# Cross-attention scores: the exponential's bias is computed on GpSimd instead of DVE

## The chip, the cores and the metric

The kernel runs on one core of a Trainium2 chip. The metric is the device time of one execution in microseconds, as the median of several runs. The engines are TensorE (PE, its weight loads PEld), VectorE (DVE), ScalarE (ACT), GpSimd (POOL) and SyncE (SP), which issues most transfers.

## What is computed

The reference is a decoder layer on 2 x 512 tokens of 512 channels: self-attention without a softmax, cross-attention to 2048 context rows, and a feed-forward part with eight experts. The change is in the cross-attention, whose core is this:

```python
q = _fq_sym(q, axis=-1)          # rounded to 127 steps, one step per token and head
k = _fq_sym(k, axis=-1)
v = _fq_sym(v, axis=2)
attn = jnp.einsum('bhqd,bhkd->bhqk', q, k)
attn = jax.nn.softmax(attn.astype(jnp.float32), axis=-1)
attn = _fq_unsigned(attn, axis=-1)   # rounded to 255 steps of the row's maximum
out = jnp.einsum('bhqk,bhkd->bhqd', attn, v)
```

There are 16 heads of 32 channels. Since the weights are rounded in steps of the row's maximum over 255, the kernel computes 255 exp(step x (s - max s)) as integers directly: it is an exponential of the integer scores s, with the scale `step` and the bias `-step x max s + ln 255`, each one number per token.

## The kernel before, in words

The kernel has five stages one after the other: constants, self-attention, keys and values of the context with the queries, the cross-attention scores (`cross_scores`), its output projection, and the feed-forward part. A block in each stage gives every engine a program of its own, written out by hand; the engines meet only at semaphores, and each engine takes its own instructions strictly in the order in which they are written. Between the blocks all engines wait for each other.

`cross_scores` works in 128 units. A unit n is one tile t of 128 tokens (8 of them) and one head h (16), for all 2048 keys. The helper `units` writes the first 15 units out, puts the middle into a hardware loop over t of 16 units each, and writes the last one out. Its buffers: `s_a`, two PSUM tiles for the scores of the first 1024 keys; `s_b`, a single PSUM tile for the second 1024 (so the next unit's scores wait until the exponential has read it); `tp`, a PSUM tile for transposes; `out`, the sums over keys of a token tile.

For unit n the engines do this:

- TensorE (lines L1302 to L1341): scores into `s_b`, once the exponential over the previous `s_b` is done (`eb_ok`); transposes of the previous unit's second half; scores into `s_a` for unit n + 1; the sums over keys of unit n - 2; transposes of the previous unit's first half.
- DVE (L1264 to L1297): two maxima over the banks of `s_b` (L1278); the maximum `top1` over the three partial ones (L1281); the bias (L1285), which multiplies `top1` by the negative step and adds ln 255; the maximum over the next unit's `s_a` (`max_a`, L1266); the cast of the transposed first half (L1293). At a tile's first head it copies that tile's 16 negative steps into `nstep_now` (L1274), at its second head the finished sums of the tile before (L1297).
- ACT (L1231 to L1258): the exponential over `s_b`, then over `s_a` (both L1252, each with a read of its accumulated sum), and the cast of the transposed second half (L1258). At a tile's first head it also copies sums and steps (L1235, L1245).
- GpSimd (L1223 to L1229): it waits for the output weights `wp`, which SP loads at the stage's start, and splits them into a high part (L1226) and a low part (L1228) for the stage after. Then it has nothing to do until the stage ends.

The exponential over `s_b` waits for `bias_ok`, which counts the biases. `bias`, `top1` and the partial maxima have two slots each, used by turns.

Of the kernel before, what the change touches and what calls it, by code (L numbers as in the profile page):

```python
# [6 lines left out]
F32 = mybir.dt.float32  # L7
# [6 lines left out]
ALU = mybir.AluOpType  # L14
# [4 lines left out]
P = 128  # L19
# [3 lines left out]
H, D = 16, 32  # L23
# [11 lines left out]
LN_PMAX = log(PMAX)  # L35
# [608 lines left out]
def at_least(n, first):  # L644
    return not isinstance(n, int) or n >= first
# [496 lines left out]
def cross_scores(nc, k_parts, v_int, q_int, q_step, q_nstep, o_raw, z_sum, wp_dram, bp_dram, wp, ident16):  # L1142
# [10 lines left out]
    with ExitStack() as ctx:  # L1153
        def sb(name, shape, dt):
            return ctx.enter_context(nc.sbuf_tensor(name, shape, dt))
# [4 lines left out]
        def sem(name):  # L1160
            return ctx.enter_context(nc.semaphore("cs_" + name))
# [4 lines left out]
        top1 = sb("cs_top1", [P, 2], F32)  # L1166


        step_now = sb("cs_step_now", [P, H], F32)
        nstep_now = sb("cs_nstep_now", [P, H], F32)  # L1170
        z_now = sb("cs_z_now", [P, H, 2], F32)
        bias = sb("cs_bias", [P, 2], F32)
        s_a = [psum(f"cs_s_a{i}", [P, HALF], F32) for i in range(2)]
# [6 lines left out]
        bias_ok = sem("bias_ok")  # L1180
        ea_ok = sem("ea_ok")
# [7 lines left out]
        max_ok = sem("max_ok")  # L1189
        top_ok = sem("top_ok")  # L1190
        act_tile = sem("act_tile")
        dve_tile = sem("dve_tile")
        w_in = sem("w_in")
        whi_ok = sem("whi_ok")
        wlo_ok = sem("wlo_ok")
# [1 line left out]
        UNITS = TT * H  # L1197

        def units(engine, step):


            for h in range(H - 1):
                step(0, h, h)
            with engine.Fori(0, TT - 1) as t:
                step(t, H - 1, t * H + H - 1)
                for h in range(H - 1):
                    step(t + 1, h, t * H + H + h)
            step(TT - 1, H - 1, UNITS - 1)
            for n in range(UNITS, UNITS + 2):
                step(TT, n - UNITS, n)  # L1210

        def exists(n):

            return not isinstance(n, int) or 0 <= n < UNITS
# [3 lines left out]
        @block.sync  # L1218
        def _(sp):
            sp.dma_start(w_raw, wp_dram.rearrange("(k p) n -> p k n", p=P)).then_inc(w_in, 16)  # L1220
            sp.dma_start(bias_p[:, :], bp_dram.partition_broadcast(P)).then_inc(w_in, 16)

        @block.gpsimd  # L1223
        def _(pool):
            pool.wait_ge(w_in, 32)
            nc.gpsimd.tensor_copy(w_hi[:, :, :], w_raw).then_inc(whi_ok, 1)  # L1226
            pool.wait_ge(whi_ok, 1)
            nc.gpsimd.tensor_tensor(w_lo[:, :, :], w_raw, w_hi[:, :, :].bitcast(F32), ALU.subtract).then_inc(wlo_ok, 1)  # L1228
            pool.wait_ge(wlo_ok, 1)  # L1229

        @block.scalar  # L1231
        def _(act):
# [29 lines left out]
        @block.vector  # L1262
        def _(v_):
            def max_a(u, n):  # L1264
                v_.wait_ge(sa_ok, n + 1)
                nc.vector.tensor_reduce(top[:, u, 0:1], s_a[u][:, :], AX_X, ALU.max).then_inc(max_ok, 1)  # L1266

            def step(t, h, n):
                u = h % 2
                if exists(n):  # L1270
                    if h == 0:
                        if at_least(n, H):
                            v_.wait_ge(bias_ok, n)
                        nc.vector.tensor_copy(nstep_now[:, :], q_nstep[:, t, :]).then_inc(dve_tile, 1)  # L1274
                        v_.wait_ge(dve_tile, t + 1)
                    for c in range(2):
                        v_.wait_ge(sb_ok, 2 * n + c + 1)
                        nc.vector.tensor_reduce(top[:, u, 1 + c:2 + c], s_b[:, c * 512:(c + 1) * 512], AX_X,  # L1278
                                                ALU.max).then_inc(max_ok, 1)
                    v_.wait_ge(max_ok, 3 * n + 3)  # L1280
                    nc.vector.tensor_reduce(top1[:, u:u + 1], top[:, u, :], AX_X, ALU.max).then_inc(top_ok, 1)  # L1281
                    v_.wait_ge(top_ok, n + 1)
                    if at_least(n, 2):
                        v_.wait_ge(ea_ok, n - 1)
                    nc.vector.tensor_scalar(bias[:, u:u + 1], top1[:, u:u + 1], nstep_now[:, h:h + 1], LN_PMAX,  # L1285
                                            ALU.mult, ALU.add).then_inc(bias_ok, 1)
                if exists(n + 1):
                    max_a(1 - u, n + 1)
                if at_least(n, 1) and exists(n - 1):
                    v_.wait_ge(ta_ok, n)  # L1290
                    if at_least(n, 3):
                        v_.wait_ge(av_ok, n - 2)
                    nc.vector.tensor_copy(pT[:, 1 - u, 0:HKT, :], tp[:, :, :].bitcast(I16)).then_inc(ra_ok, 1)  # L1293
                if h == 1 and at_least(n, H):

                    v_.wait_ge(av_ok, n - 1)
                    nc.vector.tensor_copy(o_raw[:, t - 1, :], out[:, :]).then_inc(out_read, 1)  # L1297

            max_a(0, 0)
            units(v_, step)  # L1300

        @block.tensor  # L1302
# [176 lines left out]
def cross_attention(nc, wq, bq, ctxT, wkv_in, bkv, wp, bp, v_raw, x_res, mv, rstd, ident, minus_half, ident16, ident_bf, used):  # L1479
    with ExitStack() as ctx:  # L1480
        def sb(name, shape, dt):
            return ctx.enter_context(nc.sbuf_tensor(name, shape, dt))

        k_parts = sb("k_parts", [3 * D, H, KEYS], BF16)
        v_step = sb("v_step", [P, C], F32)
        v_int = sb("v_int", [P, KT, C], BF16)

        wq_raw = v_int[:, :, :].rearrange("p t c -> p (t c)")[:, 0:2 * CK * C].bitcast(F32)\
            .rearrange("p (k c) -> p k c", k=CK)
        wq_in = ctx.enter_context(nc.semaphore("wq_in"))  # L1490
        context_keys_values(nc, ctxT, wkv_in, wq, wq_raw, wq_in, bkv, k_parts, v_raw, v_step, x_res, mv, rstd,
                            minus_half, ident_bf)
        q_step = sb("q_step", [P, TT, H], F32)
        q_nstep = sb("q_nstep", [P, TT, H], F32)
        q_int = sb("q_int", [3 * D, TT, H, P], BF16)
        cross_queries(nc, wq_raw, wq_in, bq, x_res, mv, rstd, q_int, q_step, q_nstep, v_raw, v_int, v_step,
                      ident, ident_bf)

        o_raw = v_raw[:, 0:TT, :]
        w_raw = v_raw[:, TT:TT + CK, :]  # L1500
        w_hi = sb("wp_hi", [P, CK, C], F32R)
        w_lo = sb("wp_lo", [P, CK, C], F32R)
        bias = sb("bias_p", [P, C], F32)
        z_sum = sb("z_sum", [P, TT, H, 2], F32)
        cross_scores(nc, k_parts, v_int, q_int, q_step, q_nstep, o_raw, z_sum, wp, bp, (w_raw, w_hi, w_lo, bias), ident16)
        cross_output(nc, x_res, mv, rstd, o_raw, z_sum, v_step, w_hi, w_lo, bias, ident, minus_half, used)
# [757 lines left out]
```

## Time and profile before

| | |
|---|---|
| median of 3 runs | 1251.58 us (1249.16 to 1252.71) |
| the profiled execution | 1257.09 us |
| its span in the profile | 1255.4 us |
| mean granted TensorE clock | 0.948 of full speed |
| busy: PE, DVE, ACT, POOL | 1012.5, 856.6, 708.0, 236.7 us |
| first and last exponential over `s_b` start | 418.22 and 880.29 us |

The profile is one execution on the chip. A row of its timeline gives the start of an instruction in us from the span's start, its duration, its engine and line, and what it writes and reads; a bracket at the end tells how long the engine had been idle and what released it. A row of grouped instructions gives their number, their busy time in us and the mean of one in ns. Every number of the stage stands between 412 and 888 us.

### The profile page before, as it was taken

What the parts mean: (1) busy time and instruction counts of PE and PEld (TensorE: products, weight loads), DVE (VectorE), ACT (ScalarE), POOL (GpSimd) and SP (SyncE); (2) the same over time, 40 slices, a digit from 0 to 9 for tenths busy, and PEclk for the clock granted to TensorE, in tenths of its full rate; (3) what the DMA queues carried; (4) which work ended last, traced back from release to release, by engine and by line L of the source; (5) the groups of instructions that cost most, each with busy time, mean ns of one, the idle gap of its engine ahead of it and who ended that gap; (6) DMA issues with size and microseconds to landing.
All of it is one profiled execution on the core that took longest, in us unless ns stands there. A gap on an engine that the chain in (4) does not pass through costs nothing. (4 is left out here: it accounts for less than half of the span.)

```text
span 1255.4 us, 21905 instructions
## 1 busy us (share of the span) xinstructions
PE 1012.5 (81%) x8049; PEld 682.5 (54%) x8049; DVE 856.6 (68%) x1409; ACT 708.0 (56%) x1078; POOL 236.7 (19%) x208
## 2 busy tenths in 40 slices
PE   4988988799647677777777777777679989999997
PEld 3743734688436444444444444444557756565565
DVE  6757726899698699999999999999560521111225
ACT  2355352355516799999999999999223201122210
POOL 1124033565460200000000000000533620000022
PEclk9989989899869699999999999999779999999998
DMA  8200001310000100000000000000030395132124
GB/s 322 88 1 1 1 1 68 118 45 22 9 1 1 43 2 2 2 0 0 0 0 0 0 0 0 0 0 0 1 149 26 122 381 230 67 118 68 54 86 145
DMA packets 24854, 68.14 MB, mean 54 GB/s; under 512 B 2722, under 2 KB 6818, under 8 KB 23778
## 3 DMA queue, kind: packets, MB, share of 16 engines
q1 hardware_dynamic: 20114, 52.48, 11.2%
q0 software_dynamic: 4400, 14.42, 3.6%
q8 instruction: 35, 0.57, 0.2%
q10 hardware_dynamic: 288, 0.52, 0.1%
q14 instruction: 17, 0.14, 0.0%
HBM read 49.07 MB, written 18.35 MB: 54 GB/s over the span
## 5 line engine op out<-in xcount | busy, mean ns | idle before, releaser
L1278 DVE TENSOR_REDUCE cs_top<-cs_s_b 128x1 f32<-128x512 f32 x256 | 164.7, 685 | 17.9 <-PE cs_s_b L1307 8.7
L1315 PE MATMUL cs_tp<-ident,cs_p_int 128*128 128x128 f16 x2048 | 159.1, 221 | 7.3 <-ACT cs_pT L1258 2.6
L1252 ACT ACTIVATE cs_p_int<-cs_s_b,cs_bias,cs_step_now 128x1024 int16<-128x1024 f32 x128 | 154.2, 1205 | 12.4 <-DVE cs_bias L1285 5.3
L1266 DVE TENSOR_REDUCE cs_top<-cs_s_a 128x1 f32<-128x1024 f32 x128 | 155.5, 1215 | 7.5 <-PE cs_s_a L1307 7.5
L1315 PEld LDWEIGHTS cs_tp<-ident,cs_p_int 128*128 128x128 f16 x2048 | 122.6, 98 | 60.3 <-issue 46.1
L1307 PE MATMUL cs_s_b<-k_parts,q_int 96*128 96x512 bf16 x256 | 79.3, 392 | 94.0 <-ACT cs_p_int L1252 93.7
L1252 ACT ACTIVATE cs_p_int<-cs_s_a,cs_bias,cs_step_now 128x1024 int16<-128x1024 f32 x128 | 152.9, 1194 | 0.0
L1258 ACT CAST cs_pT<-cs_tp 128x1024 bf16<-128x1024 int16 x128 | 129.6, 1012 | 3.9 <-PE cs_tp L1315 3.3
L2124 PE MATMUL ff_h<-ff_experts,ff_zgT 128*128 x368 | 112.9, 460 | 0.9 <-ACT ff_zgT L1763 0.9
L1411 POOL TENSOR_TENSOR co_o<-co_o,v_step 128x512 f32<-128x512 f32 x8 | 10.6, 1331 | 470.1 <-DVE co_o L1433 470.1
L1307 PE MATMUL cs_s_a<-k_parts,q_int 96*128 96x512 bf16 x256 | 79.8, 395 | 22.7 <-ACT cs_p_int L1252 18.3
L1293 DVE CAST cs_pT<-cs_tp 128x1024 bf16<-128x1024 int16 x128 | 87.1, 680 | 4.4 <-PE cs_tp L1315 4.0
L1341 PEld LDWEIGHTS cs_out<-v_int,cs_pT 128*128 128x128 bf16 x2048 | 70.6, 96 | 31.6 <-issue 1.7
L2124 PEld LDWEIGHTS ff_h<-ff_experts,ff_zgT 128*128 128x128 f32 x368 | 68.1, 190 | 35.5 <-issue 1.4
L1307 PEld LDWEIGHTS cs_s_b<-k_parts,q_int 96*128 (+1 forms) x256 | 14.8, 98 | 117.3 <-ACT cs_p_int L1252 110.3
L2017 DVE TENSOR_TENSOR ff_run_g<-ff_run_s,ff_h 128x352 f32<-128x352 f32 x23 | 12.0, 521 | 94.3 <-ACT ff_run_s L1800 82.8
L1341 PE MATMUL cs_out<-v_int,cs_pT 128*128 128x32 bf16 x2048 | 71.6, 177 | 0.8 <-DVE cs_pT L1293 0.8
L2147 PE MATMUL ff_py<-ff_experts,ff_gT 128*128 x138 | 63.2, 593 | 0.8 <-DVE ff_gT L1981 0.8
L1800 ACT ACTIVATE ff_run_s<-ff_h 128x352 f32<-128x352 f32 x23 | 10.7, 464 | 88.1 <-PE ff_h L2124 88.1
L233 POOL TENSOR_TENSOR stage<-stage,mask 128x512 f32<-128x512 f32 x32 | 42.8, 1339 | 92.0 <-ACT stage L291 91.9
L1980 DVE COPY ff_gT<-ff_pc 128x256 f32<-128x256 f32 x23 | 9.8, 425 | 61.1 <-PE ff_pc L2135 61.1
L505 PE MATMUL sa_pj<-sa_w_hi,sa_z_hi 128*128 128x512 f32 x96 | 40.6, 423 | 7.6 <-DVE sa_w_lo L376 4.3
(270 smaller groups left out, 2111.9 us busy)
## 6 DMA issues: line engine op xcount, KB each, us to landing
ff_experts<-in_experts_dram SPq DMA_DIRECT2D x8, 2176.0 KB, 14.9
slots<-sa_zero SPq DMA_DIRECT2D x1, 5888.0 KB, 24.6
ff_zg<-slots POOLq DMA_DIRECT2D x23, 256.0 KB, 2.9
run_y<-ff_yv SPq DMA_DIRECT2D x23, 256.0 KB, 2.0
ff_raw<-in_weights_dram SPq DMA_DIRECT2D x6, 768.0 KB, 6.0
ck_raw<-in_ctxT_dram SPq DMA_DIRECT2D x8, 512.0 KB, 3.4
stage<-in_cwkv_dram SPq DMA_DIRECT2D x2, 1024.0 KB, 6.2
out_dram<-x_res SPq DMA_DIRECT2D x8, 256.0 KB, 2.0
```

The lines of the kernel that those rows point to most:

```text
L233: pool.tensor_tensor(diag, diag, mask[:, :].unsqueeze(1).broadcast_to([P, GH, P]), ALU.mult).then_inc(masked, 1)
L505: ins = nc.tensor.matmul(out, a(k), w[:, m, k, :], start=(k == 0 and i == 0), stop=(k == CK - 1 and i == 2))
L1252: nc.scalar.activation(p_int[:, u, half * HALF:(half + 1) * HALF], s[:, :], ACT.Exp, bias=bias[:, u:u + 1], scale=step_now[:, h:h + 1], ac ...
L1258: nc.scalar.copy(pT[:, u, HKT:KT, :], tp[:, :, :].bitcast(I16)).then_inc(rb_ok, 1)
L1266: nc.vector.tensor_reduce(top[:, u, 0:1], s_a[u][:, :], AX_X, ALU.max).then_inc(max_ok, 1)
L1278: nc.vector.tensor_reduce(top[:, u, 1 + c:2 + c], s_b[:, c * 512:(c + 1) * 512], AX_X, ALU.max).then_inc(max_ok, 1)
L1293: nc.vector.tensor_copy(pT[:, 1 - u, 0:HKT, :], tp[:, :, :].bitcast(I16)).then_inc(ra_ok, 1)
L1307: ins = nc.tensor.matmul(s[:, c * 512:(c + 1) * 512], q_int[0:3 * D, t, h, :], k_parts[0:3 * D, h, keys:keys + 512], start=True, stop=True)
L1315: ins = nc.tensor.transpose(tp[:, k, :], p_int[:, u, key:key + P].bitcast(F16), ident16[:, :])
L1341: ins = nc.tensor.matmul(out[:, head * D:(head + 1) * D], pT[:, u, k, :], v_int[:, k, head * D:(head + 1) * D], start=(k == 0), stop=(k == ...
L2124: ins = nc.tensor.matmul(out[u % 2][:, 0:I_W], zgT[:, u % 2, k, :], w, start=(k == 0), stop=(k == CK - 1))
L2147: ins = nc.tensor.matmul(py[u % 2][:, :], gT[0:rows, u % 2, j, :], w, start=(j == 0), stop=(j == DN - 1))
```

## The change

GpSimd computes the bias of every unit, in 128 instructions written out behind its two on the output weights. It reads the negative step from the table `q_nstep` of all tiles. DVE no longer has the bias nor the copy of the steps. Because `top1` is now read by another engine, DVE waits before it writes `top1` until the bias two units back has been computed.

```diff
-        nstep_now = sb("cs_nstep_now", [P, H], F32)
...
-        dve_tile = sem("dve_tile")
...
             pool.wait_ge(whi_ok, 1)
             nc.gpsimd.tensor_tensor(w_lo[:, :, :], w_raw, w_hi[:, :, :].bitcast(F32), ALU.subtract).then_inc(wlo_ok, 1)
             pool.wait_ge(wlo_ok, 1)
+            for n in range(UNITS):
+                u = n % 2
+                pool.wait_ge(top_ok, n + 1)
+                if n >= 2:
+                    pool.wait_ge(ea_ok, n - 1)
+                nc.gpsimd.tensor_scalar(bias[:, u:u + 1], top1[:, u:u + 1], q_nstep[:, n // H, n % H:n % H + 1], LN_PMAX,
+                                        ALU.mult, ALU.add).then_inc(bias_ok, 1)
...
                 if exists(n):
-                    if h == 0:
-                        if at_least(n, H):
-                            v_.wait_ge(bias_ok, n)
-                        nc.vector.tensor_copy(nstep_now[:, :], q_nstep[:, t, :]).then_inc(dve_tile, 1)
-                        v_.wait_ge(dve_tile, t + 1)
                     for c in range(2):
                         v_.wait_ge(sb_ok, 2 * n + c + 1)
                         nc.vector.tensor_reduce(top[:, u, 1 + c:2 + c], s_b[:, c * 512:(c + 1) * 512], AX_X,
                                                 ALU.max).then_inc(max_ok, 1)
                     v_.wait_ge(max_ok, 3 * n + 3)
+                    if at_least(n, 2):
+                        v_.wait_ge(bias_ok, n - 1)
                     nc.vector.tensor_reduce(top1[:, u:u + 1], top[:, u, :], AX_X, ALU.max).then_inc(top_ok, 1)
-                    v_.wait_ge(top_ok, n + 1)
-                    if at_least(n, 2):
-                        v_.wait_ge(ea_ok, n - 1)
-                    nc.vector.tensor_scalar(bias[:, u:u + 1], top1[:, u:u + 1], nstep_now[:, h:h + 1], LN_PMAX,
-                                            ALU.mult, ALU.add).then_inc(bias_ok, 1)
                 if exists(n + 1):
                     max_a(1 - u, n + 1)
```

On DVE, in the units that are written out (the third one of them, behind the cast of the unit before), the order was this; `cs_top` is the name of both the partial maxima and `top1`:

```order
L1278 TENSOR_REDUCE cs_top<-cs_s_b 128x1 [waits cs_sb_ok] x2
L1281 TENSOR_REDUCE cs_top<-cs_top 128x1 [waits cs_max_ok]
L1285 TENSOR_SCALAR cs_bias<-cs_top,cs_nstep_now 128x1 [waits cs_ea_ok,cs_top_ok]
L1266 TENSOR_REDUCE cs_top<-cs_s_a 128x1 [waits cs_sa_ok]
L1293 CAST cs_pT<-cs_tp 128x1024 [waits cs_ta_ok]
```

With the change it is this (L1283 is `top1`, L1271 `max_a`, L1290 the cast):

```order
L1278 TENSOR_REDUCE cs_top<-cs_s_b 128x1 [waits cs_sb_ok] x2
L1283 TENSOR_REDUCE cs_top<-cs_top 128x1 [waits cs_bias_ok,cs_max_ok]
L1271 TENSOR_REDUCE cs_top<-cs_s_a 128x1 [waits cs_sa_ok]
L1290 CAST cs_pT<-cs_tp 128x1024 [waits cs_ta_ok]
```

The bias has left DVE's queue, and `top1` has a second wait.

On GpSimd the stage had these rows, from the block's start to the next block's:

```order
L1223 UNCONDITIONAL_BRANCH [waits barrier_Pool_Activation_PE_DVE_SP_gather]
L1226 CAST wp_hi<-stage 128x2048 [waits cs_w_in]
L1228 TENSOR_TENSOR wp_lo<-stage,wp_hi 128x2048 [waits cs_whi_ok]
L1153 UNCONDITIONAL_BRANCH [waits cs_wlo_ok]
```

With the change it has these:

```order
L1221 UNCONDITIONAL_BRANCH [waits barrier_Pool_Activation_PE_DVE_SP_gather]
L1224 CAST wp_hi<-stage 128x2048 [waits cs_w_in]
L1226 TENSOR_TENSOR wp_lo<-stage,wp_hi 128x2048 [waits cs_whi_ok]
L1233 TENSOR_SCALAR cs_bias<-cs_top,q_nstep 128x1 [waits cs_top_ok,cs_wlo_ok]
L1233 TENSOR_SCALAR cs_bias<-cs_top,q_nstep 128x1 [waits cs_top_ok]
L1233 TENSOR_SCALAR cs_bias<-cs_top,q_nstep 128x1 [waits cs_ea_ok,cs_top_ok] x126
L1153 UNCONDITIONAL_BRANCH
```

The 128 biases stand behind the two instructions on the weights, and the first of them waits for the low part (`cs_wlo_ok`).

## Rows read from the trace of the kernel before

**Rows 1.** Timeline of one unit in the middle of the stage, 699 to 703 us.

```profile
699.30 1.20 ACT L1252 ACTIVATE cs_p_int<-cs_s_b,cs_bias,cs_step_now 128x1024 int16<-128x1024 f32 x1
...
700.31 0.68 DVE L1293 CAST cs_pT<-cs_tp 128x1024 bf16<-128x1024 int16 x1
...
700.65 0.60 PE L1307 MATMUL cs_s_b<-k_parts,q_int 96*128 96x512 bf16 x2 [0.65 <-ACT cs_p_int L1252]
701.08 1.29 DVE L1278 TENSOR_REDUCE cs_top<-cs_s_b 128x1 f32<-128x512 f32 x2
...
701.78 1.01 ACT L1258 CAST cs_pT<-cs_tp 128x1024 bf16<-128x1024 int16 x1
...
702.40 0.16 DVE L1281 TENSOR_REDUCE cs_top<-cs_top 128x1 f32<-128x3 f32 x1
702.59 0.21 DVE L1285 TENSOR_SCALAR cs_bias<-cs_top,cs_nstep_now 128x1 f32<-128x1 f32 x1
702.72 1.21 DVE L1266 TENSOR_REDUCE cs_top<-cs_s_a 128x1 f32<-128x1024 f32 x1
702.84 1.20 ACT L1252 ACTIVATE cs_p_int<-cs_s_b,cs_bias,cs_step_now 128x1024 int16<-128x1024 f32 x1
```

**Rows 2.** Timeline, units where ACT (422 to 427) or DVE (483) ran without a pause.

```profile
422.40 1.21 ACT L1252 ACTIVATE cs_p_int<-cs_s_b,cs_bias,cs_step_now 128x1024 int16<-128x1024 f32 x1
...
425.69 1.01 ACT L1258 CAST cs_pT<-cs_tp 128x1024 bf16<-128x1024 int16 x1 [0.80 <-PE cs_tp L1315]
...
426.60 1.21 ACT L1252 ACTIVATE cs_p_int<-cs_s_b,cs_bias,cs_step_now 128x1024 int16<-128x1024 f32 x1
...
483.10 0.68 DVE L1297 COPY stage<-cs_out 128x512 f32 x1
...
483.70 1.28 DVE L1278 TENSOR_REDUCE cs_top<-cs_s_b 128x1 f32<-128x512 f32 x2
```

**Rows 3.** Timeline, biases and their exponentials, the first and last of 116 pairs.

```profile
430.01 0.21 DVE L1285 TENSOR_SCALAR cs_bias<-cs_top,cs_nstep_now 128x1 f32<-128x1 f32 x1
...
430.29 1.21 ACT L1252 ACTIVATE cs_p_int<-cs_s_b,cs_bias,cs_step_now 128x1024 int16<-128x1024 f32 x1
...
880.04 0.21 DVE L1285 TENSOR_SCALAR cs_bias<-cs_top,cs_nstep_now 128x1 f32<-128x1 f32 x1
880.29 1.20 ACT L1252 ACTIVATE cs_p_int<-cs_s_b,cs_bias,cs_step_now 128x1024 int16<-128x1024 f32 x1
```

**Rows 4.** Timeline, handoffs to and from GpSimd in earlier stages.

```profile
9.14 0.15 DVE L355 TENSOR_SCALAR sa_ve<-sa_mv 128x1 f32<-128x1 f32 x1
9.38 0.58 POOL L222 TENSOR_TENSOR sa_rstd<-sa_ve,minus_half 128x1 f32<-128x1 f32 x1 [5.46 <-DVE sa_ve L355]
...
268.02 1.50 POOL L791 TENSOR_TENSOR ck_kq<-ck_kint,ck_step 128x512 f32<-128x512 f32 x1
269.55 0.62 ACT L832 CAST ck_parts<-ck_kq 128x512 bf16<-128x512 f32 x1 [1.38 <-POOL ck_kq L791]
```

**Rows 5.** Groups of GpSimd's instructions by line and shape: busy us, mean ns.

```profile
L1828 POOL TENSOR_TENSOR ff_dn_lo<-ff_raw,ff_dn_hi 128x512 fp32r<-128x512 f32 x3 | 3.9, 1293 | 0.0
...
L69 POOL CAST ident<-ident 128x128 f16<-128x128 f32 x1 | 0.3, 290 | 0.0
...
L215 POOL MEMSET sa_eps<- 128x1 f32 x1 | 0.1, 100 | 0.0
```

**Rows 6.** Timeline of the stage's start, ACT and GpSimd.

```profile
416.93 1.28 ACT L1252 ACT_TABLE_LOAD   x1 [4.03 <-DVE cs_bias L1285]
...
418.47 1.89 POOL L1226 CAST wp_hi<-stage 128x2048 fp32r<-128x2048 f32 x1 [46.45 <-DMA bias_p<-in_cbp_dram]
...
420.44 4.50 POOL L1228 TENSOR_TENSOR wp_lo<-stage,wp_hi 128x2048 fp32r<-128x2048 f32 x1
```

**Rows 7.** Windows: length, engines' busy us (instructions), granted clock, DMA share, GB/s.

```profile
420.00:428.00 8.00, 7.46 (x57) 4.62 (x56) 6.56 (x12) 6.41 (x11) 4.87 (x2) 0.50 0.00 0
500.00:640.00 140.00, 103.90 (x1386) 65.86 (x1384) 132.28 (x236) 135.79 (x199) 0.00 (x0) 1.00 0.00 0
```

## The prediction

> **What bounds the stage now.** The change touches one stage, the cross-attention scores: 128 units (8 token tiles by 16 heads) in one steady rhythm. I read the timeline of one ordinary unit first, to find which chain sets its length, and then how often that unit stands for the others.
>
> In [rows 1] the exponential over s_b starts at 699.30 and the next unit's at 702.84: a unit is 3.54 us. One chain fills it with no gap. From the exponential's start it takes 1.35 us until TensorE, which needs s_b free, starts the next scores (700.65); 0.43 until the first bank is there and DVE's two maxima start (701.08); 1.32 until the small maximum top1 (702.40); 0.19 until the bias (702.59); 0.25 until the exponential (702.84). That is 1.35 + 0.43 + 1.32 + 0.19 + 0.25 = 3.54. It goes round through ACT, PE, DVE and back, so a nanosecond added to any link is added to the unit.
>
> ACT and DVE look as full, but each has a little to spare. ACT's cast at 701.78 lets the exponential start 1.06 later [rows 1]; where ACT alone decided, it started 0.91 after the cast, 425.69 to 426.60 [rows 2]. So ACT has 0.15 us spare. On DVE the cast at 700.31 is 0.77 ahead of the maxima [rows 1], while a copy of the same length was followed after 0.60, 483.10 to 483.70 [rows 2]: 0.17 spare. The chain through the bias bounds, not an engine.
>
> It bounds nearly everywhere. Of the 127 spacings between these exponentials, 116 end with an exponential that starts 0.24 to 0.33 us after its bias does, almost all at 0.25; the first of them is the pair 430.01 and 430.29, the last 880.04 and 880.29 [rows 3]. The other units wait for the copies at a tile's change or for TensorE at its lower clock.
>
> **What the change does to the chain.** It takes the bias from DVE and puts it on GpSimd, which costs two handoffs between engines and GpSimd's own instruction in place of DVE's.
>
> *The link.* Before, from the start of top1 to the exponential: 0.19 + 0.25 = 0.44 us. After: top1 itself 0.16 [rows 1]; DVE to GpSimd 0.09, from the end of an addition at 9.14 + 0.15 = 9.29 to GpSimd's start at 9.38 [rows 4]; the instruction on GpSimd, X; GpSimd to ACT 0.03, from 268.02 + 1.50 = 269.52 to 269.55 [rows 4]. That is 0.28 + X, so a unit grows by X - 0.16.
>
> *X.* No row has this instruction, so I bound it. The lower end is GpSimd's memset of 128x1, 0.10 us [rows 5], which reads nothing. The upper end is the power of one column at 9.38, 0.58 us [rows 4], which reads two operands and has a costly operation. Between them stand fixed costs read off pairs of sizes: the cast takes 290 ns for 128 columns [rows 5] and 1.89 us for 2048 [rows 6], 0.83 ns a column, so 290 - 107 = 183 ns are fixed; the two-input subtraction takes 1293 ns for 512 [rows 5] and 4.50 us for 2048 [rows 6], 2.09 ns a column, so 1293 - 1069 = 224 ns are fixed. The new instruction has two operands in memory and two steps, so it is nearest to the subtraction. On DVE the bias takes 0.21 [rows 1] against 0.15 for a one-column addition of a constant [rows 4]; those 0.06 for the second operand and step, added, give X = 0.22 + 0.06 = 0.28, say **0.29**. A unit grows by 0.13.
>
> The Trainium skill (GPSIMD Engine Reference, section 7, Performance pitfalls for Q7 kernels) speaks against moving so small an operation: every small read command costs about 102 cycles that do not overlap with the one before. At that page's 1.2 GHz this is an estimated 85 ns for each operand; put on the cast's 183 ns, which hold one read, X would be 0.27, a unit would grow by 0.11 and the total below would be 2.2 us less. No row shows such a command alone.
>
> *How many units.* 116 spacings hang on the bias. In seven of them DVE's copy of the finished tile (L1297) comes before the maxima and DVE is late; those are below. In 109 the growth counts whole: 109 x 0.13 = **+14.2 us**. In the other eleven something else ends the wait and covers it.
>
> *DVE's relief.* Without the bias DVE can start max_a about 0.20 earlier: now 0.19 + 0.13 = 0.32 after top1 (702.40, 702.59, 702.72 in [rows 1]), then some 0.12. In most units this only adds to DVE's 0.17 spare, since TensorE's first bank comes last, so it is worth nothing. In the seven units with the copy it comes off: 7 x 0.20 = **-1.4 us**. The copy of the steps (L1274), also gone, was once a tile in the same spare time: nothing. The new wait before top1, for the bias two units back, is long satisfied; behind it stand max_a and the cast, which would be late if it were not.
>
> *The start.* GpSimd's queue has the output weights ahead of the loop. They land at 418.47, the high part takes 1.89, and the low part runs from 420.44 for 4.50, to 424.94 [rows 6]. Nobody waited for that. Now the first bias stands behind it: 424.94 + 0.08 for the wait + 0.29 + 0.03 = 425.34 instead of 416.93, when ACT's table load began [rows 6]. All later work hangs on this exponential, as s_b is needed for the next scores: **+8.4 us**, once.
>
> GpSimd has nothing else in its queue until the stage ends, and no queue of transfers is passed. Sum: 14.2 + 8.4 - 1.4 = **+21.2 us**. The profiled execution took 1257.09, so 1278.3 for it; it stands 5.5 over the median of the runs, 1251.58, and against that median I forecast **1272.8 us**, 1.7% slower.
>
> **Rivals.** *GpSimd is as quick as its memset.* With X = 0.10 a unit shrinks by 0.06: 109 x -0.06 = -6.5, inside ACT's 0.15 spare; the start costs 8.2; with the -1.4 of DVE the sum is +0.3, or 1251.9, no longer slower. For: the 0.10 row. Against: it reads nothing, and both rows that read have 0.18 or more fixed. The point from which it decides: within 0.3% (3.8 us, about what a measurement of this kernel can tell from no change) needs X at or under 0.13; faster by as much needs 0.06, under any row. Chance 7%, of which 2% for faster.
>
> *GpSimd is as slow as the power.* X = 0.58: a unit grows by 0.42, 109 x 0.42 = 45.8, the start 8.7, and nothing for DVE, as the longer unit covers the copy anyway: +54.5, or 1306. For: it is the only measured one-column, two-input row, and a first use may fetch something. Against: the power's own arithmetic. From X = 0.46 on it is outside my range. Chance 9%.
>
> *TensorE falls to its lower clock.* A longer unit leaves TensorE idle longer. At a granted 0.50 (1.2 GHz), in the stretch 420 to 428 [rows 7], right after an idle stretch, a unit took 422.40 to 426.60 = 4.20 us [rows 2, 7], not 3.54. In all 109 units that would be 109 x 0.66 = +71.9, with the start +80, or 1332. Against: from 500 to 640 the granted clock is 1.00 (2.4 GHz) with TensorE waiting in each unit [rows 7], and 0.13 is little on top. The Trainium skill (TensorE: Matmul & The Clock Gate, Part 1) says that the clock follows how busy TensorE was; the stretches agree in kind. Chance 4%.
>
> **Numbers.** My forecast, X from 0.18 to 0.46, has the remaining 80%. At 0.18 a unit grows by 0.02: 2.2 + 8.3 - 1.4 = +9.1, or 1261; at 0.46 by 0.30: 32.7 + 8.6 - 0.8 (the longer unit covers part of the copies) = +40.5, or 1292. Less some 3 us at the low end for the spread of the runs (1249.16 to 1252.71), the range is 1258 to 1292. Faster 2%, same 5%, slower 93%: only the first rival is not slower.
>
> **What would show it.** Right: the first exponential of the stage 8.4 us later; GpSimd's bias rows near 0.29; unit spacing 3.67; ACT idle before the exponential, released by GpSimd, over 14 us; DVE's gaps before the maxima growing by some 0.3 a unit. The start term is wrong if the first bias does not wait for the low weights. The main term is wrong if the spacing stays at 3.54, or if the new link is not the sum of its four pieces. A granted clock near 0.50 in the stage would mean the third rival.

## The result, and the profile after

The changed kernel took 1273.28 us (median of 4 runs, 1271.43 to 1277.36), the kernel before 1251.96 (4 runs, 1249.16 to 1252.71). The ratio of the runs is 1.0181, with a 95% interval of 1.016 to 1.0202 (the two medians alone give 1.0170, inside it). The forecast was 1272.8 us, slower, in a range of 1258 to 1292.

This is the timeline of one unit in the middle of the stage, which answers to [rows 1]:

```profile
699.67 1.21 ACT L1257 ACTIVATE cs_p_int<-cs_s_b,cs_bias,cs_step_now 128x1024 int16<-128x1024 f32 x1 [0.20 <-POOL cs_bias L1233]
...
701.02 0.60 PE L1304 MATMUL cs_s_b<-k_parts,q_int 96*128 96x512 bf16 x2 [0.80 <-ACT cs_p_int L1257]
...
701.45 1.29 DVE L1278 TENSOR_REDUCE cs_top<-cs_s_b 128x1 f32<-128x512 f32 x2 [0.34 <-PE cs_s_b L1304]
...
702.77 0.16 DVE L1283 TENSOR_REDUCE cs_top<-cs_top 128x1 f32<-128x3 f32 x1
702.93 1.23 DVE L1271 TENSOR_REDUCE cs_top<-cs_s_a 128x1 f32<-128x1024 f32 x1
703.02 0.27 POOL L1233 TENSOR_SCALAR cs_bias<-cs_top,q_nstep 128x1 f32<-128x1 f32 x1 [3.39 <-DVE cs_top L1283]
...
703.32 1.21 ACT L1257 ACTIVATE cs_p_int<-cs_s_b,cs_bias,cs_step_now 128x1024 int16<-128x1024 f32 x1 [0.20 <-POOL cs_bias L1233]
```

Compare it link by link. From the exponential to TensorE's scores it is again 1.35 us, to DVE's maxima 0.43, to top1 1.32. Only the last link differs: top1 to bias 0.25 (0.19 before), bias to exponential 0.30 (0.25 before). The unit is 3.65 us long instead of 3.54. The brackets have grown with it: ACT waits 0.20 for GpSimd (before, 0.05 between the end of its cast and the exponential), TensorE 0.80 for ACT (0.65 before), and DVE, for which the row of before shows no pause, 0.34 for TensorE.

The page's groups of the stage say that this holds everywhere. The first two lines are of the kernel before, the others of the changed one:

```profile
L1278 DVE TENSOR_REDUCE cs_top<-cs_s_b 128x1 f32<-128x512 f32 x256 | 164.7, 685 | 17.9 <-PE cs_s_b L1307 8.7
...
L1252 ACT ACTIVATE cs_p_int<-cs_s_b,cs_bias,cs_step_now 128x1024 int16<-128x1024 f32 x128 | 154.2, 1205 | 12.4 <-DVE cs_bias L1285 5.3
```

```profile
L1278 DVE TENSOR_REDUCE cs_top<-cs_s_b 128x1 f32<-128x512 f32 x256 | 164.7, 685 | 58.9 <-PE cs_s_b L1304 58.8
...
L1257 ACT ACTIVATE cs_p_int<-cs_s_b,cs_bias,cs_step_now 128x1024 int16<-128x1024 f32 x128 | 154.2, 1205 | 27.9 <-POOL cs_bias L1233 25.7
...
L1233 POOL TENSOR_SCALAR cs_bias<-cs_top,q_nstep 128x1 f32<-128x1 f32 x128 | 34.2, 267 | 440.7 <-DVE cs_top L1283 440.6
```

GpSimd's bias takes 267 ns and GpSimd has 440 us of idle time around it; that its work is small and the engine free helps nothing, since the chain waits for nearly every one of the 128. DVE lost work and gained waiting before its maxima, 58.9 us instead of 17.9; ACT's idle time before the exponential went from 12.4 to 27.9 us.

The stage's start, which answers to [rows 6], with two more rows of the kernel before ahead of it:

```profile
413.78 1.23 DVE L1266 TENSOR_REDUCE cs_top<-cs_s_a 128x1 f32<-128x1024 f32 x1 [6.08 <-PE cs_s_a L1307]
...
416.44 0.15 DVE L1281 TENSOR_REDUCE cs_top<-cs_top 128x1 f32<-128x3 f32 x1
```

```profile
410.62 1.23 DVE L1271 TENSOR_REDUCE cs_top<-cs_s_a 128x1 f32<-128x1024 f32 x1 [6.07 <-PE cs_s_a L1304]
...
413.07 0.16 DVE L1283 TENSOR_REDUCE cs_top<-cs_top 128x1 f32<-128x3 f32 x1
...
415.52 1.89 POOL L1224 CAST wp_hi<-stage 128x2048 fp32r<-128x2048 f32 x1 [46.68 <-DMA bias_p<-in_cbp_dram]
417.49 4.50 POOL L1226 TENSOR_TENSOR wp_lo<-stage,wp_hi 128x2048 fp32r<-128x2048 f32 x1
422.10 0.26 POOL L1233 TENSOR_SCALAR cs_bias<-cs_top,q_nstep 128x1 f32<-128x1 f32 x1
422.44 1.28 ACT L1257 ACT_TABLE_LOAD   x1 [12.70 <-POOL cs_bias L1233]
```

The first maximum is ready at 413.07 + 0.16 and its bias is computed at 422.10, behind the low part of the weights. Counted from the first max_a, the table load comes 422.44 - 410.62 = 11.82 us later; before, it was 416.93 - 413.78 = 3.15. So 8.7 us are lost at the start.

The two profiled executions differ by 14.3 us (1271.43 against 1257.09), not by the 21 of the medians. By stages: up to the first max_a -3.2 (410.62 against 413.78), the start +8.7, from the first to the last exponential over s_b +11.1 (423.74 to 896.9 is 473.2; 418.22 to 880.29 was 462.1), from there to the end of the span -2.3 (372.8 against 375.1). What the change touches is +19.8. The other -5.5 lie in stages whose code is the same, and the profiled execution of before was itself 5 us over its median.

### The profile page after: what moved, and what is told of

Same layout as the page of the kernel before. It is cut to its first block and busy times, and to the rows that moved or that the text cites. A ratio compares the mean times of both kernels' runs of the same rounds, so it can differ in the third digit from the quotient of the medians.

```text
span 1269.7 us, 22001 instructions
## 1 busy us (share of the span) xinstructions
PE 1002.6 (79%) x8049; PEld 687.5 (54%) x8049; DVE 838.6 (66%) x1273; ACT 704.1 (55%) x1078; POOL 270.8 (21%) x336
## 3 DMA queue, kind: packets, MB, share of 16 engines
q1 hardware_dynamic: 20114, 52.48, 11.1%
## 5 line engine op out<-in xcount | busy, mean ns | idle before, releaser
L1278 DVE TENSOR_REDUCE cs_top<-cs_s_b 128x1 f32<-128x512 f32 x256 | 164.7, 685 | 58.9 <-PE cs_s_b L1304 58.8
L1257 ACT ACTIVATE cs_p_int<-cs_s_b,cs_bias,cs_step_now 128x1024 int16<-128x1024 f32 x128 | 154.2, 1205 | 27.9 <-POOL cs_bias L1233 25.7
L1271 DVE TENSOR_REDUCE cs_top<-cs_s_a 128x1 f32<-128x1024 f32 x128 | 156.7, 1224 | 9.1 <-PE cs_s_a L1304 8.4
L1312 PEld LDWEIGHTS cs_tp<-ident,cs_p_int 128*128 128x128 f16 x2048 | 129.5, 98 | 45.0 <-issue 7.3
L1233 POOL TENSOR_SCALAR cs_bias<-cs_top,q_nstep 128x1 f32<-128x1 f32 x128 | 34.2, 267 | 440.7 <-DVE cs_top L1283 440.6
L2121 PE MATMUL ff_h<-ff_experts,ff_zgT 128*128 x368 | 115.8, 469 | 0.9 <-ACT ff_zgT L1760 0.9
L1290 DVE CAST cs_pT<-cs_tp 128x1024 bf16<-128x1024 int16 x128 | 87.1, 680 | 4.6 <-PE cs_tp L1312 4.3
L1849 POOL DMA_DIRECT2D ff_zg<-slots x23 | 12.5, 541 | 162.6 <-PE ff_pc L2109 159.4
```

Source lines behind the costliest of these rows:

```text
L1257: nc.scalar.activation(p_int[:, u, half * HALF:(half + 1) * HALF], s[:, :], ACT.Exp, bias=bias[:, u:u + 1], scale=step_now[:, h:h + 1], ac ...
L1312: ins = nc.tensor.transpose(tp[:, k, :], p_int[:, u, key:key + P].bitcast(F16), ident16[:, :])
L2121: ins = nc.tensor.matmul(out[u % 2][:, 0:I_W], zgT[:, u % 2, k, :], w, start=(k == 0), stop=(k == CK - 1))
```

## The experiments

Theory: one chain through ACT, TensorE, DVE and the bias sets the unit's length; the change lengthened its last link, and besides made the first bias wait for the weights. Rivals: the start alone, or the start not at all; DVE or ACT as the bound, so that freed or added time of theirs counts.

**e1, the start taken out.** The weights are split in four pieces for each part and done behind the biases of units 4 to 11.

```diff
-            pool.wait_ge(w_in, 32)
-            nc.gpsimd.tensor_copy(w_hi[:, :, :], w_raw).then_inc(whi_ok, 1)
...
             for n in range(UNITS):
...
+                if 4 <= n < 4 + CK:
+                    k = n - 4
...
+                    nc.gpsimd.tensor_copy(w_hi[:, k, :], w_raw[:, k, :]).then_inc(whi_ok, 1)
+                elif 4 + CK <= n < 4 + 2 * CK:
+                    k = n - 4 - CK
+                    pool.wait_ge(whi_ok, k + 1)
+                    nc.gpsimd.tensor_tensor(w_lo[:, k, :], w_raw[:, k, :], w_hi[:, k, :].bitcast(F32),
+                                            ALU.subtract).then_inc(wlo_ok, 1)
```

> The changed kernel, with the output weights split in four pieces for each part, done by GpSimd behind the biases of units 4 to 11, so that the first bias waits for nothing but its maximum. Chain theory: the start's cost (8.9 us between the two profiles) goes, the unit spacing stays at 3.65 us, and about 12 us of the loss stay: near 1263 us. Rival 1, the start is covered by later slack and costs nothing: still 1273. Rival 2, the whole loss is the start: near 1252 and a spacing of 3.54.

Measured: 1262.87 us against 1252.34 for the kernel before, ratio 1.0083 (1.0062 to 1.0104). From its timeline, the first bias and a later one with a piece behind it:

```profile
415.61 0.16 DVE L1289 TENSOR_REDUCE cs_top<-cs_top 128x1 f32<-128x3 f32 x1
415.87 0.26 POOL L1228 TENSOR_SCALAR cs_bias<-cs_top,q_nstep 128x1 f32<-128x1 f32 x1 [46.27 <-DVE cs_top L1289]
416.22 1.28 ACT L1263 ACT_TABLE_LOAD   x1 [3.94 <-POOL cs_bias L1228]
...
433.11 0.26 POOL L1228 TENSOR_SCALAR cs_bias<-cs_top,q_nstep 128x1 f32<-128x1 f32 x1 [3.38 <-DVE cs_top L1289]
433.41 1.20 ACT L1263 ACTIVATE cs_p_int<-cs_s_b,cs_bias,cs_step_now 128x1024 int16<-128x1024 f32 x1 [0.20 <-POOL cs_bias L1228]
433.44 0.61 POOL L1234 CAST wp_hi<-stage 128x512 fp32r<-128x512 f32 x1
436.76 0.26 POOL L1228 TENSOR_SCALAR cs_bias<-cs_top,q_nstep 128x1 f32<-128x1 f32 x1 [2.71 <-DVE cs_top L1289]
```

The first bias starts 0.26 after its maximum, and the pieces fit into GpSimd's pauses (the next bias still waits 2.71 for DVE). The spacing stays at 3.65. The start is gone and the longer link remains, as the theory had it; both rivals, at 1273 and 1252, are out. The stage's stretch from the first to the last exponential is 12.0 us longer than before (474.1 against 462.1).

**e2, the start alone.** In the kernel before, DVE's first bias waits for the low part of the weights.

```diff
                     v_.wait_ge(top_ok, n + 1)
+                    if isinstance(n, int) and n == 0:
+                        v_.wait_ge(wlo_ok, 1)
```

> The kernel before, its bias on DVE, but the bias of unit 0 waits for GpSimd's low part of the output weights. Chain theory: the stage's first exponential is 8.4 to 8.9 us later, the spacing stays at 3.54 us, and the time is 8 to 9 us longer: near 1260.5 us. Rival 1 (covered later): 1252. Rival 2 (the start is the whole loss, for TensorE's clock falls in the pause and stays low): 1268 or more.

Measured: 1259.64 us, ratio 1.0058 (1.0037 to 1.0079), or 4.6 to 9.9 us. From its timeline:

```profile
415.65 0.15 DVE L1281 TENSOR_REDUCE cs_top<-cs_top 128x1 f32<-128x3 f32 x1
...
424.33 0.21 DVE L1287 TENSOR_SCALAR cs_bias<-cs_top,cs_nstep_now 128x1 f32<-128x1 f32 x1 [8.53 <-POOL wp_lo L1228]
...
424.63 1.28 ACT L1252 ACT_TABLE_LOAD   x1 [12.52 <-DVE cs_bias L1287]
```

top1 starts at 415.65, the table load at 424.63, 8.98 later, where it had been 0.49 (416.44 to 416.93); so 8.5 us are lost there, and the spacing is 3.54. The clock did not make the pause dearer.

From the first to the last exponential e2's profile is 1.6 us shorter than that of the kernel before (460.4 against 462.1): it has none of the longer units that the last section describes. So 6.9 of the 8.5 us remain, near the 7.3 measured.

The two parts, 10.5 and 7.3 us, add up to 17.8 where the change as a whole has 21.3. With the intervals (7.8 to 13.0, 4.6 to 9.9, 20.0 to 25.3) the sum can be the same. In the profiles the parts are 12.0 for e1 and 8.5 - 1.6 for e2, 18.9 in all, beside 11.1 + 8.7 = 19.8 for the change.

**e3, a cheaper link.** As e1, with constants in GpSimd's instruction in place of the step. This leaves the step out of the bias.

```diff
-                nc.gpsimd.tensor_scalar(bias[:, u:u + 1], top1[:, u:u + 1], q_nstep[:, n // H, n % H:n % H + 1], LN_PMAX,
+                nc.gpsimd.tensor_scalar(bias[:, u:u + 1], top1[:, u:u + 1], 0.0, 1.0,
```

> As e1, but GpSimd's instruction has constants instead of the step from the table: the bias is 0 x maximum + 1.0, so the step is left out of the bias. Chain theory: whatever GpSimd's instruction takes, X, the spacing is 3.38 + X, as 3.65 = 3.38 + 0.27. If the operand read from memory costs 0.06 (as on DVE) or 0.085 (the estimate from the skill's figure for a small read command), X is 0.21 or 0.18 and the spacing 3.59 or 3.56; if it costs nothing, 0.27 and 3.65. Rival, DVE or ACT bounds the unit by now: 3.65 whatever X is.

Measured: one run, 1254.16 us, of which only the spacing is used. First a line from the view of the tile `cs_bias` (least, median and greatest ns), then ACT's line from the page, then the link in an ordinary unit:

```profile
L1228 POOL TENSOR_SCALAR cs_bias<-cs_top x128: 192/192/193, 413.4 to 879.9; 128x1 f32<-128x1 f32 x128
```

```profile
L1263 ACT ACTIVATE cs_p_int<-cs_s_b,cs_bias,cs_step_now 128x1024 int16<-128x1024 f32 x128 | 154.2, 1205 | 17.9 <-POOL cs_bias L1228 4.4
```

```profile
510.77 0.16 DVE L1289 TENSOR_REDUCE cs_top<-cs_top 128x1 f32<-128x3 f32 x1
...
511.01 0.19 POOL L1228 TENSOR_SCALAR cs_bias<-cs_top 128x1 f32<-128x1 f32 x1 [3.37 <-DVE cs_top L1289]
511.24 1.20 ACT L1263 ACTIVATE cs_p_int<-cs_s_b,cs_bias,cs_step_now 128x1024 int16<-128x1024 f32 x1
```

The instruction takes 192 ns, where it took 264 in e1 and 267 in the changed kernel, and the most common spacing is 3.57, which is 3.38 + 0.19. ACT's idle time before the exponential is 17.9 us, where it was 26.9 in e1.

**e4, a dearer link.** As e1, with the product and the sum as two instructions, the second waiting for the first.

```diff
+                nc.gpsimd.tensor_scalar(top2[:, u:u + 1], top1[:, u:u + 1], q_nstep[:, n // H, n % H:n % H + 1], 0.0,
+                                        ALU.mult, ALU.add).then_inc(top2_ok, 1)
+                pool.wait_ge(top2_ok, n + 1)
+                nc.gpsimd.tensor_scalar(bias[:, u:u + 1], top2[:, u:u + 1], 1.0, LN_PMAX,
+                                        ALU.mult, ALU.add).then_inc(bias_ok, 1)
```

> As e1, but GpSimd computes the bias in two instructions, the second of which waits for the first. Chain theory: the link grows by a second instruction, 0.18 to 0.27 us, and its wait, 0.08 to 0.10: a spacing of 3.91 to 4.02 us and a time of 1291 to 1303 us. Rival, the added time falls partly into spare time: under 3.85.

Measured: one run, 1296.84 us. Its timeline:

```profile
703.50 0.16 DVE L1294 TENSOR_REDUCE cs_top<-cs_top 128x1 f32<-128x3 f32 x1
703.75 0.26 POOL L1230 TENSOR_SCALAR cs_top<-cs_top,q_nstep 128x1 f32<-128x1 f32 x1 [3.38 <-DVE cs_top L1294]
...
704.10 0.19 POOL L1233 TENSOR_SCALAR cs_bias<-cs_top 128x1 f32<-128x1 f32 x1
...
704.33 1.20 ACT L1268 ACTIVATE cs_p_int<-cs_s_b,cs_bias,cs_step_now 128x1024 int16<-128x1024 f32 x1
```

The second instruction and its wait add 704.10 + 0.19 - (703.75 + 0.26) = 0.28 us, and the spacing is 3.93, 0.28 over e1's. Nothing of it fell into spare time.

Four links of different length now stand side by side, each measured from the start of top1 to the start of the exponential, with the most common spacing of the units:

| kernel | link, us | spacing, us | rest of the chain |
|---|---|---|---|
| before | 0.44 | 3.54 | 3.10 |
| e3 | 0.24 + 0.23 = 0.47 | 3.57 | 3.10 |
| changed, e1 | 0.25 + 0.30 = 0.55 | 3.65 | 3.10 |
| e4 | 0.83 | 3.93 | 3.10 |

The rest is the same 3.10 us in all four. This is what a chain does, and what an engine as the bound would not.

**e5, DVE's relief undone.** As e1, with one small instruction on DVE behind top1.

```diff
                     nc.vector.tensor_reduce(top1[:, u:u + 1], top[:, u, :], AX_X, ALU.max).then_inc(top_ok, 1)
+                    nc.vector.tensor_scalar(spare[:, :], q_nstep[:, 0, 0:1], q_nstep[:, 0, 1:2], LN_PMAX,
+                                            ALU.mult, ALU.add)
```

> As e1, with one small DVE instruction of the bias's shape behind the maximum top1, which nobody waits for: DVE's relief is undone. Chain theory: the relief was worth nothing in an ordinary unit, so the spacing stays at 3.65 us; only the seven units with the copy of the finished tile go from 3.81 to about 3.95, 1 us in all, so within 2 us of e1's 1262.9. Rival, the freed DVE time pays for part of the new link: the spacing grows by the instruction's slot, 0.13, to 3.78, and the time to about 1277.

Measured: one run, 1265.55 us, 2.7 above e1's median, spacing 3.65, units with the copy 3.83 to 3.84 where no lower clock disturbed them. It tells less than meant. Its timeline:

```profile
700.26 0.15 DVE L1291 TENSOR_REDUCE cs_top<-cs_top 128x1 f32<-128x3 f32 x1
700.33 0.20 DVE L1293 TENSOR_SCALAR cs_spare<-q_nstep 128x1 f32<-128x1 f32 x1
700.45 1.22 DVE L1279 TENSOR_REDUCE cs_top<-cs_s_a 128x1 f32<-128x1024 f32 x1
```

max_a starts 0.19 after top1, against 0.16 without the instruction (702.77, 702.93 above): only 0.03 of the relief was undone. The instruction waits for nothing, and its row overlaps those of both its neighbours. With DVE's bias in between, max_a had started 0.32 after top1 (702.40 to 702.72 in [rows 1]): the bias waited for top1 and began 0.03 behind its end. So e5 does not test its rival; e6 and e7 do.

**e6 and e7, DVE loaded further.** The kernel before, with one or three small instructions behind max_a, off the chain.

```diff
                 if exists(n + 1):
                     max_a(1 - u, n + 1)
+                    for i in range(EXTRA):
+                        nc.vector.tensor_scalar(spare[:, i:i + 1], q_nstep[:, 0, 0:1], q_nstep[:, 0, 1:2], LN_PMAX,
+                                                ALU.mult, ALU.add)
```

> The kernel before with one more small DVE instruction of the bias's shape in each unit, behind max_a, off the chain. Chain theory: its slot of about 0.13 us fits into DVE's 0.17 spare, so the spacing stays at 3.54; the seven copy units pay 0.13 each, so 1 us in all. Rival, DVE bounds the unit: 3.67 and 1268.

> The same with three such instructions. Chain theory: 3 x 0.13 = 0.39 us is 0.22 over DVE's spare 0.17, so the spacing is 3.76 and the time 24 to 28 us longer. Rival, DVE bounds the unit already: 3.93 and 1300. If DVE's spare were larger than I read it: under 3.70.

Measured: e6 1254.03 us with a spacing of 3.54, e7 1275.04 with 3.73, one run each; the kernel before had 1253.37 on that chip. So e7 is 21.7 us longer, a little under the 24 to 28 expected. From e6 and then from e7:

```profile
703.42 0.20 DVE L1292 TENSOR_SCALAR cs_spare<-q_nstep 128x1 f32<-128x1 f32 x1
...
703.54 0.68 DVE L1298 CAST cs_pT<-cs_tp 128x1024 bf16<-128x1024 int16 x1
```

```profile
703.36 0.45 DVE L1292 TENSOR_SCALAR cs_spare<-q_nstep 128x1 f32<-128x1 f32 x3
703.73 0.68 DVE L1298 CAST cs_pT<-cs_tp 128x1024 bf16<-128x1024 int16 x1
```

One instruction takes 0.12 us of DVE and costs the ordinary unit nothing; three take 0.37 and cost 0.19. So DVE had 0.18 us spare in a unit, where I had read 0.17; three instructions were to take 0.39 and cost 0.22. In the units with the copy, where DVE is late, the one instruction costs its full 0.12 (4.08 instead of 3.96). DVE busy to 94% was not the bound; freeing it could not pay for the link.

**e8, what GpSimd can hide.** The kernel before, its bias on DVE; instead, the copies at a tile's change go to GpSimd, which makes them by halves of eight heads, eight units ahead of their use.

```diff
+            for i in range(2 * TT):
+                pool.wait_ge(ea_ok, (i + 1) * HH)
+                if i + 2 < 2 * TT:
+                    steps(i + 2)
+                nc.gpsimd.tensor_copy(z_sum[:, i // 2, half(i), :], z_now[:, half(i), :]).then_inc(z_ok, 1)
...
-                if h == 0:
-                    if at_least(n, H):
-                        keep_sums(t - 1, n)
-                    nc.scalar.copy(step_now[:, :], q_step[:, t, :]).then_inc(act_tile, 1)
-                    act.wait_ge(act_tile, 2 * t + 1)
+                if h % HH == 0:
+                    act.wait_ge(step_ok, 2 * t + h // HH + 1)
+                    if at_least(n, H):
+                        act.wait_ge(z_ok, 2 * t + h // HH - 1)
```

Here `steps(i)` copies half a tile's steps and negative steps; DVE's copy (L1274) is replaced by a wait in the same way.

> The kernel before, its bias on DVE; the copies of the steps (ACT, DVE) and of the sums (ACT) at a tile's change go to GpSimd, in halves of eight heads, each eight units ahead of its use. Chain theory: these copies need no short handoff, so GpSimd hides them; the seven units of 4.18 us shrink to 3.54 to 3.6, 4.1 to 4.5 us in all, and the time is near 1247.9. Rival, the unit at a tile's change is held by something else (the loop's branch, TensorE): no change, 1252.

Measured: 1245.88 us (6 runs) against 1253.37, ratio 0.9938 (0.9918 to 0.9959). It is 0.6% faster than the kernel before. A tile's change, first in the timeline of the kernel before, then in that of e8:

```profile
476.75 0.20 ACT L1245 COPY cs_step_now<-q_step 128x16 f32 x1
...
477.44 1.21 ACT L1252 ACTIVATE cs_p_int<-cs_s_b,cs_bias,cs_step_now 128x1024 int16<-128x1024 f32 x1 [0.49 <-ACT cs_step_now L1245]
```

```profile
473.93 0.19 POOL L1231 COPY cs_step_now<-q_step 128x8 f32<-128x8 f32 x1 [28.19 <-ACT cs_p_int L1263]
...
474.06 0.19 POOL L1232 COPY cs_nstep_now<-q_nstep 128x8 f32<-128x8 f32 x1
474.18 0.20 POOL L1245 COPY z_sum<-cs_z_now 128x16 f32<-128x16 f32 x1
475.00 1.20 ACT L1263 ACTIVATE cs_p_int<-cs_s_b,cs_bias,cs_step_now 128x1024 int16<-128x1024 f32 x1 [0.17 <-DVE cs_bias L1292]
```

The exponential is released by its bias again, not by a copy, and the seven units at a tile's change take 3.62 us. GpSimd's three copies take 0.19 to 0.20 us each, and the exponential does not wait for them.

## Why the prediction was right

- *The chain.* That it bounds, and that a link's growth counts whole, was shown by the table of four links.
- *The link.* Forecast 0.28 + X = 0.57 us, measured 0.55. The handoffs came out as taken from other stages: 702.77 + 0.16 to 703.02 is 0.09, 703.02 + 0.27 to 703.32 is 0.03.
- *X.* Forecast 0.29, measured 0.267. The operand in memory costs 267 - 192 = 75 ns by e3, where I had put 60 after DVE's rows; the fixed cost without it is 192, where the two-input subtraction had given 224. That subtraction reads two operands already, so adding 60 for the second one counted part of it twice, and 0.28 was rounded up to 0.29. The estimate from the Trainium skill (GPSIMD Engine Reference, section 7) was 85 ns for such a read and 0.27 for the whole: closer than mine. The page states its figure for kernels that issue many small reads; that it holds for an operand of this instruction was my reading, and the 75 ns bear it out in size.
- *The number of units.* Forecast 109 at +0.13, or 14.2 us; at the measured 0.11 the same 109 make 12.0. In the two profiles 106 of the 127 spacings grew by about 0.11.
- *DVE's relief.* Nothing in ordinary units, as forecast; e6 and e7 show the spare time that hides it. In the units with the copy the spacing fell from 3.96 to 3.82, 7 x 0.14 = 1.0 us instead of 1.4: I had taken max_a to start 0.12 after top1, and it starts 0.16 after. Four of the seven show this in these two profiles; the other three have a unit at the lower clock in one or the other.
- *The start.* Forecast 8.4, measured 8.7 in the changed kernel and 8.5 in e2. In the changed kernel the weights landed 415.52 - 413.07 = 2.45 us after the first top1 began, against 2.03 before. Counted from top1 the loss is 8.9: the copy of the steps on DVE, which I had put at nothing, had delayed the first top1 by 0.2 (2.66 after the first max_a, now 2.45).
- *The sum.* 12.0 - 1.0 is 11.0 and the stage's stretch grew by 11.1; with the start 19.8, forecast 21.2, medians 21.3. So the median agrees better than the terms do. That 1272.8 stands 0.5 from the median is in part luck: the main term was 2.2 too large, and the medians have 1.5 more than the terms that the profiles show, for which no row accounts. That 11.0 meets the 11.1 so closely is luck too, as the units at the lower clock differ between the two profiles.
- *The signs.* The spacing was to be 3.67 and is 3.65. ACT's wait for GpSimd was to be over 14 us and is 25.7, in which the 0.05 a unit that ACT stood idle before is contained; all its idle time there grew by 15.5. DVE's gaps were to grow by some 0.3 a unit: e1, without the start, has 50.0 us where the kernel before has 17.9, which is 0.25 a unit.
- *The rivals.* A memset-like GpSimd and a power-like one fell with X. The clock stayed: over 500 to 640 us it is 1.00 in the changed kernel too. At a much longer unit it does fall more often, as below.

## What to carry to other kernels

When engines all look full, follow one unit round its chain first: an engine that is 94% busy can be beside the bound, and an idle one can be on it. Moving small instructions to an idle engine paid here where they could run ahead of their use (e8); on the chain it cost two handoffs and the other engine's fixed time, in each turn. Look at what stands in the new engine's queue already: here two instructions that nobody had waited for delayed everything once.

## What was not expected of the hardware

With the longest unit TensorE's lower clock came more often. These are windows of the stage's ordinary part, of the kernel before, of e4, of e8 and of e2 (the last four columns: GpSimd's busy time, the granted clock, the DMA share, GB/s):

```profile
430.00:880.00 450.00, 335.12 (x4469) 213.33 (x4465) 424.09 (x758) 434.80 (x635) 0.00 (x0) 0.99 0.00 0
```

```profile
430.00:924.00 494.00, 347.11 (x4454) 232.04 (x4452) 407.38 (x625) 429.62 (x632) 63.59 (x255) 0.94 0.00 0
```

```profile
428.00:873.00 445.00, 333.39 (x4479) 211.94 (x4475) 423.85 (x753) 432.69 (x621) 6.49 (x43) 1.00 0.00 0
```

```profile
436.00:885.00 449.00, 333.88 (x4473) 212.41 (x4472) 424.34 (x760) 435.38 (x635) 0.00 (x0) 1.00 0.00 0
```

At 3.93 us a unit the mean granted clock is 0.94, at 3.54 it is 0.99, and in e8, where the pauses at a tile's change are gone as well, 1.00. Neither the unit's length nor those pauses decide it alone: e2, with the same 3.54 and the same pauses as the kernel before, has 1.00.

This bears on what e8 gained. Between the first and the last exponential its profile is 5.4 us shorter than that of the kernel before (456.7 against 462.1). Of these, 4.2 are the seven units at a tile's change (4.40 once and 4.18 six times, now 3.62). Another 1.2 are four longer units right behind a tile's change (3.75 and 4.18 instead of 3.54, 4.25 and 4.03 instead of 3.96). They lie at or right behind two stretches where the granted clock of the kernel before is 0.50 (479.5 to 482.5 and 653.6 to 656.5 us), and e8 has none of them. By the medians e8 gained 7.5 us (5.1 to 10.3 by its interval); where the other 2 us come from was not tested.
